# ScalarE's reciprocal square root in place of square root and reciprocal, and three fillers fewer, in a one-core tower kernel

### Which function is being tuned?

```python
def reference(x, W1, b1, ln_g, ln_b, W2, b2, route_id, Wi, bi, Wr, br, Ws, bs, Wo, bo):   # x: 16 x 1024 bytes
    s = x / 127.5 - 1.0                                  # the features of a token are |s|, 64 times
    f = |s| @ W1 + b1
    h = gelu(layernorm(f) * ln_g + ln_b) @ W2 + b2       # hidden 128, out 64; eps 1e-5
    n = layernorm(h)
    h = h + softmax(n @ n.T / 8) @ n                     # per sequence of 1024
    f = layernorm(h)
    f = relu(f @ Wi.T + bi)
    for l in range(2):                                   # route_id picks one of 16 experts
        f = relu(f @ Ws[l].T + bs[l] + f @ Wr[l, e].T + br[l, e] + f)
    return h + f @ Wo.T + bo
```

### What does the change do?

ScalarE computes the reciprocal square root in one activation at both places, and VectorE's two reciprocals are gone; the Newton steps stay. The warm-up activations, which make the tables load early, name the new function too. In the last sequence the activation writes straight to the tile that the reciprocal wrote. The fillers between the folded weights and the network are five instead of eight.

```diff
-PREP_PARTS = 23
+PREP_PARTS = 22
...
             m.then_inc(s_gw_rows, 1)
-            keep_awake(8, ps_c[:, :])
+            keep_awake(5, ps_c[:, :])
             pe.wait_ge(s_w_rows, 2)
...
-            act.activation(warm[:, 2:3], eps_sb[:, 0:1], ACT.Sqrt).then_inc(s_warm, 1)
+            act.activation(warm[:, 2:3], eps_sb[:, 0:1], ACT.Abs_reciprocal_sqrt).then_inc(s_warm, 1)
...
             act.wait_ge(s_prep, PREP_VAR)
-            act.activation(tok_y[:, 0, :], tok_v[:, :], ACT.Sqrt).then_inc(s_root, 1)
+            act.activation(tok_y[:, 1, :], tok_v[:, :], ACT.Abs_reciprocal_sqrt).then_inc(s_root, 1)
...
-            act.activation(warm[:, 1:2], eps_sb[:, 0:1], ACT.Sqrt).then_inc(s_warm, 1)
+            act.activation(warm[:, 1:2], eps_sb[:, 0:1], ACT.Abs_reciprocal_sqrt).then_inc(s_warm, 1)
...
-            act.activation(lnstat[:, 1, 1, :], lnstat[:, 1, 0, :], ACT.Sqrt, bias=eps_sb[:, 0:1]).then_inc(end["std"], 1)
+            act.activation(lnstat[:, 0, 0, :], lnstat[:, 1, 0, :], ACT.Abs_reciprocal_sqrt, bias=eps_sb[:, 0:1]).then_inc(end["root0"], 1)
...
             dve.wait_ge(s_root, 1)
-            step(dve.reciprocal(tok_y[:, 1, :], tok_y[:, 0, :]))
             step(dve.scalar_tensor_tensor(tok_y[:, 2, :], tok_y[:, 1, :], -0.5, tok_y[:, 1, :], ALU.mult, ALU.mult))
...
-            dve.wait_ge(end["std"], 1)
-            step_root(dve.reciprocal(first, lnstat[:, 1, 1, :]))
+            dve.wait_ge(end["root0"], 1)
             step_root(dve.scalar_tensor_tensor(half_sq, first, -0.5, first, ALU.mult, ALU.mult))
```

More of the change, by code:

```diff
@@ L273, in tower @@
         s_wide = [sem(f"s_wide{n}") for n in range(2)]
-        END = ("std", "root", "yn_t_dve", "yn_t_act", "h1_act", "h1_dve", "l1", "h2_act", "h2_dve", "l2",
+        END = ("root0", "root", "yn_t_dve", "yn_t_act", "h1_act", "h1_dve", "l1", "h2_act", "h2_dve", "l2",
                "h3_act", "h3_dve", "h3_late", "wo", "y", "ytt", "out", "store")
```

### What did one profiled run look like?

How to read it: one execution, slowest core, us unless ns; L and a number is a source line. 1 busy time by engine, 2 the same in 40 slices (tenths; PEclk the granted TensorE clock), 3 DMA queues, 4 the chain that set the end, 5 groups by cost and what they waited for, 6 DMA issues and landing times.

```text
span 338.9 us, 7337 instructions
## 1 busy us (share of the span) xinstructions
PE 330.3 (97%) x2139; PEld 137.7 (41%) x2139; DVE 266.7 (79%) x473; ACT 254.6 (75%) x496; POOL 155.9 (46%) x163
## 2 busy tenths in 40 slices
PE   6999999999999999999999999999999999999995
PEld 2334443334434344444434443434444434433553
DVE  6979998776777988888889887978787986836563
ACT  1479776777877878787979788787878787777772
POOL 6303320354654556555654747273738464713210
PEclk9999999999999999999999999999999999999999
DMA  4500320135335426353534444445444345534403
GB/s 102 222 25 1 66 61 2 31 93 95 95 65 115 105 78 141 79 109 93 124 93 105 96 109 107 110 93 124 93 108 104 99 93 124 118 110 114 100 0 93
DMA packets 76490, 31.29 MB, mean 92 GB/s; under 512 B 65766, under 2 KB 74216, under 8 KB 76344
## 3 DMA queue, kind: packets, MB, share of 16 engines
q1 hardware_dynamic: 74420, 28.36, 36.1%
q0 software_dynamic: 320, 2.38, 2.0%
q10 hardware_dynamic: 1732, 0.33, 0.4%
HBM read 2.68 MB, written 4.46 MB: 21 GB/s over the span
## 4 chain that ended last, share of the span: by engine, by line
PE 86%; DVE 5%; DMA 2%; SPq 2%; ACT 2%; issue 2%; POOL 0%; ACTq 0%
PE ps_o L707 32%; PE ps_s L623 24%; PE ps_a L735 3%; PE ps_c L770 3%; PE ps_c L715 3%; PE ps_a L753 2%; PE ps_b L754 2%; PE ps_a L754 2%; PE ps_b L756 2%; PE ps_a L756 2%; PE ps_b L753 2%; PE ps_o L632 2%; PE ps_a L632 1%; ACT probs L947 1%; DMA yn_t<-hl 1%
## 5 line engine op out<-in xcount | busy, mean ns | idle before, releaser
L967 ACT ACTIVATE probs<-ps_s 128x1024 f32<-128x1024 f32 x128 | 130.6, 1037 | 10.7 <-PE ps_s L623 8.3
L707 PE MATMUL ps_o<-probs,xn 128*64 128x512 f32 x512 | 118.0, 599 | 0.0
L623 PE MATMUL ps_s<-lo_hi,hi_lo 64*128 64x512 f16 x256 | 76.7, 378 | 0.0
L623 PE MATMUL ps_s<-hi_lo,lo_hi 64*128 64x512 f16 x256 | 75.8, 378 | 0.0
L527 POOL TENSOR_TENSOR lnstat<-lnstat,minus_half 128x8 f32<-128x8 f32 x31 | 60.8, 1963 | 2.4
L707 PEld LDWEIGHTS ps_o<-probs,xn 128*64 128x64 f32 x512 | 33.5, 136 | 66.7 <-issue 60.7
L1290 DVE SCALAR_TENSOR_TENSOR h_lo<-h,h_hi 128x512 f16<-128x512 f32 x56 | 46.0, 822 | 5.8
L533 POOL TENSOR_TENSOR hl<-xn,hl 128x512 f16<-128x512 f32 x16 | 18.5, 1159 | 67.8 <-DVE hl L1266 67.8
L623 PE MATMUL ps_s<-hi_lo 64*128 64x512 f16 x128 | 48.1, 376 | 0.0
L623 PE MATMUL ps_s<-lo_hi 64*128 64x512 f16 x128 | 48.1, 376 | 0.0
L1285 DVE TENSOR_SCALAR h_hi<-h 128x512 f16<-128x512 f32 x56 | 32.1, 573 | 16.2 <-ACT h L990 16.2
(11 more groups left out here) (215 smaller groups left out, 594.1 us busy)
## 6 DMA issues: line engine op xcount, KB each, us to landing
wsel<-table SPq DMA_DIRECT2D x56, 129.0 KB, 2.0
lo_hi<-hi_lo SPq DMA_DIRECT2D x32, 128.0 KB, 2.3
out_h<-y_out SPq DMA_DIRECT2D x15, 256.0 KB, 2.6
stage<-in_experts POOLq DMA_DIRECT2D x1, 2064.0 KB, 8.0
wide<-stage SPq DMA_DIRECT2D x8, 129.0 KB, 2.0
hi_lo<-hl SPq DMA_TRANSPOSE x16, 3.1
yn_t<-hl SPq DMA_TRANSPOSE x15, 3.1
y_turned<-y_part SPq DMA_TRANSPOSE x12, 3.1
```

The lines of the kernel that those rows point to most:

```text
L623: m = pe.matmul(ps_s[:, c % 2, f * HALF:(f + 1) * HALF], keys[f][:, c * P:(c + 1) * P], queries[f][:, f * HALF:(f + 1) * HALF], start=(n = ...
L707: m = pe.matmul(ps_o[f * D:(f + 1) * D, :], xn[:, q, c * D:(c + 1) * D], probs[:, c, f * HALF:(f + 1) * HALF], start=(c == 0), stop=(c == ...
L967: act.activation(probs[:, c, :], ps_s[:, c % 2, :], ACT.Exp, scale=float(D) ** -0.5, accum_out=denom[:, q, c:c + 1]).then_inc(s_exp, 1)
```

### How fast was the old version?

| | |
|---|---|
| median of 3 runs | 341.4 us (341.4 to 341.47) |
| profiled execution, its own time | 341.44 us |
| its span in the profile | 338.9 us |
| PE busy | 330.3 us, 97% |
| DVE busy | 266.7 us, 79% |
| ACT busy | 254.6 us, 75% |
| POOL busy | 155.9 us, 46% |
| PE's share of the chain that ended last | 86% |

### Did it help?

The edit hardly moved the run time (-0.35%).

The changed kernel takes 340.0 us (median of 7 runs, 339.93 to 340.58) against 341.4 us (7 runs of the kernel before, 341.11 to 341.58): a ratio of 0.9965, 95% interval 0.9956 to 0.9974, which is 0.9 to 1.5 us less. 340.5 us had been forecast, in a range of 339.9 to 341.1. The profiled execution took 340.0 us and its span is 337.8 us.

What follows compares the result with a forecast made beforehand. TensorE was taken to set the pace over most of the span, but only to wait ahead of the network. About 0.8 us at the start plus 0.1 at the end made 0.9: 341.4 becomes 340.5 us, range 339.9 to 341.1.

Steps and rivals of the forecast that it cites:

- That the start of the network would move and everything behind it would follow as a whole: Ahead of the network: removing the reciprocal, 0.96 us plus 0.02 us handover, brings rows at 13.27 instead of 14.24 us, shifting later stages.
- That the fillers must be cut for it: TensorE ahead of the network: eight fillers would end near 14.1 us, eating most of the gain; five end near 13.3.
- That 0.15 us would be lost where VectorE meets GpSimd, leaving 0.8 us at the start: Newton step beside GpSimd's work on the folded weights: meetings cost 0.15 us, leaving about 0.8 us of gain.
- the way to a slower kernel that the forecast feared: GpSimd's four folded-weight operations each lose some 0.4 us, delaying weights, fillers and network: about 341.7 us; chance of slower 0.05.
- That the small reciprocal at the end would give 0.1 us: Last sequence's root: reciprocal of 0.20 us and 0.04 us handover goes; weight loads idled 0.19 us for yn; 0.1 us counted.

### Why the kernel became faster, and what the prediction had right and wrong

The main cause is VectorE's 128x128 reciprocal ahead of the network of the tokens. It took 0.95 us on the one chain that everything waited for; without it the first matmul of the network comes 10.57 us after TensorE's first matmul instead of 11.22, 0.65 us earlier, and in the two profiles no stage behind it gives that back. With both reciprocals put back unread, and all else as changed, the start was at 11.21 us again and the time at 341.54 us against 341.42. The ratio of 0.9965 is worth 1.2 us: 0.65 us of it is this start, 0.39 us lies outside the profile's span (below), and the rest is within what the runs scatter.

The forecast was 0.9 us less, 340.5 us; 340.0 us was measured, inside the range. Direction and main cause were right, the sum was not: two of its terms were too large, by 0.15 and 0.1 us, and 0.39 us was not counted at all, so that the total lay as near as it did is partly luck. Step by step:

- *That the start of the network would move and everything behind it would follow as a whole*: right. The changed kernel's profile is 0.75 us ahead of the other's when the network begins (0.10 us of it is an input that came earlier), and still 0.75 to 0.77 us ahead up to 180 us.
- *That the fillers must be cut for it*: right. With eight fillers again the rows came as early, but the network started at 14.27 us instead of 13.63, and the kernel took 340.81 us. Five were only just few enough: forecast to end near 13.3 us, at 0.22 us each, they took 1.25 us and ended at 13.52 us, 0.03 us after the rows. In that execution, earlier rows would have gained next to nothing.
- *That 0.15 us would be lost where VectorE meets GpSimd, leaving 0.8 us at the start*: the mechanism was right and the size too small. The four operations behind the root grew from 1.65 to 2.00 us, so of the reciprocal's 0.98 us with its handover 0.33 us went, and 0.65 us was left. With GpSimd's work moved earlier, three of the four took 0.29 us each and only the one that began behind a GpSimd operation was long, 0.64 us. The Trainium skill, in "SBUF — State Buffer", section "Who interferes with whom", says that a VectorE instruction with two SBUF inputs contends with a GpSimd instruction that reads SBUF, and that the order in which they issue decides which of them blocks. The traces agree: in the changed kernel each of the four began behind a GpSimd operation and ended 0.15 us after it, the product of 0.71 us among them, which had begun 0.10 us behind GpSimd's subtraction. What was too small is that all four would wait in turn, where two had before: with the reciprocal gone, the rows follow GpSimd's work on the folded weights, and with that work moved earlier the network began 10.20 us after TensorE's first matmul instead of 10.57. In the changed kernel the waiting fell on VectorE alone, which was always the later one: GpSimd's three steps kept their 0.97, 0.39 and 0.66 us, so the way to a slower kernel that the forecast feared, weights made late by VectorE, did not come. (The 341.7 us given for it was low: estimated from the trace of the kernel before, four operations longer by 0.4 us each would have put the weights at 13.07 us and the network near 15.0, 0.6 us behind its old start, and the time near 342 us.) Where VectorE began first, by 0.07 us in the kernel with GpSimd's work moved earlier, it was GpSimd's operation that grew, from 0.66 to 0.75 us.
- *That the small reciprocal at the end would give 0.1 us*: wrong. The step that failed was reading 0.19 us of idle time before a weight load as a wait on the critical path. The matmuls queued ahead of the transposes of `yn` ended that late anyway: from the squares of the last sequence's layer norm to the first transpose it was 3.43 us without the reciprocal and 3.43 or 3.44 us with it, and with the end changed alone the ratio was 1.0006 (0.9993 to 1.0018).
- *Not in the sum at all*: the time outside the span, that is, an execution's time less what its profile spans. It fell from 2.57 to 2.18 us, and was 2.55 us again with two unread reciprocals added as VectorE's very last instructions, where they delay nothing that the trace shows. It went with the number of VectorE's instructions in all nine sets of runs (473 instructions: 2.54 to 2.59 us; 472: 2.28 and 2.31; 471: 2.12 to 2.18), not with TensorE's three fillers and not with ScalarE's function. Whether any VectorE instruction does it or only a reciprocal, and what happens in that time, these runs leave open; every one that was added or removed was a reciprocal.
- *The growth of this lead from 0.75 to 1.06 us between 180 us and the end of the profiles* is no effect of the change that could be shown. From the first exponentials of the attention to the last the profiles of the eight kernels took 269.2 to 269.84 us; the changed kernel's was the shortest and the kernel before's, 269.51, the second shortest. What makes TensorE wait at one of the inner layers in one execution and not in another was not tried.

### What carries over to other kernels?

Ahead of a pipeline that one engine then fills, time taken out of a short chain of dependent instructions can be kept to the end, as the 0.65 us of earlier start was here, so look there first; work placed behind the chain only to keep TensorE busy has to shrink by about the same time, or it becomes the wait, here 0.64 us of it. Before counting a gain, look at what else runs in the new place: here VectorE's operations, moved beside GpSimd's, gave back 0.33 of the 0.98 us, a third. And idle time before a weight load is no gain by itself: compare when the matmul begins that follows the work queued ahead of it.

### What was not expected of the hardware?

- An execution's time less its span depended on the program: 0.39 us less for two VectorE instructions fewer, though the span holds everything that the trace records.
- The fillers at the start run at one rate and then at double that rate, and the moment differs between executions. In the changed kernel their weight loads came every 0.43 us up to 9.17 us and then nine in 1.82 us, 0.22 us apart, which for 512 columns is first the 1.2 GHz level and then the 2.4 GHz one, while the profile's granted clock reads 1.00 for the whole stretch. The rate doubled at 7.8 us at the earliest (so with GpSimd's work moved earlier, where the first matmul behind these fillers, that of the folded weights, began at 10.95) and at 10.55 us at the latest (with the unread reciprocals in the old places, that matmul at 12.39). The engine had been running fillers without a break since about 4.5 us in all of them. The Trainium skill, in "TensorE: Matmul & The Clock Gate", section "What's actually happening", says that the number of matmuls at the lower rate changes from run to run of one kernel; these profiles, each of a kernel of its own, agree with a spread of 7.8 to 10.55 us. Whether the five fillers ahead of the network or the rows come last can hang on this: in the changed kernel, where the doubling came at about 9.5 us, the fillers ended at 13.52 us and the rows at 13.49.
